# VectorE's half of the output product reads its row from SBUF instead of PSUM

**Profile.** One profiled execution on the slowest core, in us unless ns is written; L12 is line 12 of the kernel. 1 busy time (PEld: TensorE's weight loads), 2 busy tenths in 40 slices (PEclk: granted clock), 3 DMA queues, 4 the chain that ended last, 5 costly groups with the idle time before them and its releaser, 6 DMA issues.

```text
span 4246.2 us, 27496 instructions
## 1 busy us (share of the span) xinstructions
PE 3489.2 (82%) x9408; PEld 1626.6 (38%) x9408; DVE 3222.3 (76%) x2098; ACT 2017.0 (48%) x2105; POOL 3025.6 (71%) x1422
## 2 busy tenths in 40 slices
PE   5666666577998999587998997788999996899999
PEld 2222222245344334254343342363333332644443
DVE  5999899989888888989888889898888895100000
ACT  2434344354665657455755565455656553211111
POOL 3888788789888889798988898798899893000000
PEclk8777778788999999788999998898999998999999
DMA  2111111111232223112332232112222231012222
GB/s 80 56 45 45 44 45 65 51 36 57 100 98 97 97 94 107 61 40 70 106 108 83 99 117 84 41 63 84 95 99 95 99 107 36 23 52 75 76 77 69
DMA packets 79411, 316.26 MB, mean 74 GB/s; under 512 B 9244, under 2 KB 16284, under 8 KB 79272
## 3 DMA queue, kind: packets, MB, share of 16 engines
q1 hardware_dynamic: 79272, 314.51, 22.0%
HBM read 306.55 MB, written 7.93 MB: 74 GB/s over the span
## 4 chain that ended last, share of the span: by engine, by line
PE 36%; DVE 29%; ACT 17%; issue 9%; POOL 8%; DMA 0%; SPq 0%; DVEq 0%; POOLq 0%; ACTq 0%
DVE h L1022 18%; PE ps L1540 12%; PE ps L1561 10%; ACT ps L656 6%; DVE dbu L1007 5%; POOL h L515 5%; POOL acc L536 3%; ACT L656 3%; ACT hid L797 2%; PE ps L1258 2%; PE ps L1405 2%; PE ps L1437 2%; ACT L797 2%; PE ps L1458 2%; ACT L646 1%
## 5 line engine op out<-in xcount | busy, mean ns | idle before, releaser
L1022 DVE TENSOR_TENSOR_SCAN h<-ps,dbu 128x1024 f32<-128x1024 f32 x768 | 1756.1, 2287 | 201.7 <-ACT ps L656 153.1
L515 POOL TENSOR_TENSOR h<-h,cbc 128x1024 f32<-128x1024 f32 (+1 forms) x768 | 1523.6, 1989 | 427.1 <-DVE h L1022 425.4
L656 ACT ACTIVATE ps<-dt,ch 128x1024 f32<-128x1024 f32 x768 | 858.7, 1118 | 1426.8 <-DVE h L1022 1424.9
L536 POOL TENSOR_TENSOR acc<-acc,h 128x1024 f32<-128x1024 f32 x602 | 1426.5, 2383 | 92.0 <-DVE h L1034 59.9
L1561 PE MATMUL ps<-hid,ring 128*128 128x512 f32 x2304 | 1077.8, 608 | 2.2 <-DVE x L1165 2.2
L1540 PE MATMUL ps<-xln,ring 128*128 128x512 f32 x2304 | 1044.0, 597 | 27.2 <-ACT dt L646 19.6
L1007 DVE TENSOR_TENSOR dbu<-dtu,ps 128x1536 f32<-128x1536 f32 (+2 forms) x576 | 897.5, 1558 | 109.4 <-PE ps L1370 107.5
L1561 PEld LDWEIGHTS ps<-hid,ring 128*128 128x128 f32 x2304 | 447.1, 195 | 534.9 <-issue 496.3
L1540 PEld LDWEIGHTS ps<-xln,ring 128*128 128x128 f32 x2304 | 438.2, 191 | 549.5 <-issue 513.7
L1370 PE MATMUL ps<-bcs,sel 128*128 128x512 bf16 (+2 forms) x576 | 224.2, 389 | 299.4 <-DVE dbu L1007 187.6
L797 ACT ACTIVATE hid<-ps,b_sb 128x512 f32<-128x512 f32 x384 | 254.1, 686 | 442.9 <-PE ps L1540 441.1
(11 more groups left out here) (138 smaller groups left out, 2186.7 us busy)
## 6 DMA issues: line engine op xcount, KB each, us to landing
ring<-in_wpk SPq DMA_DIRECT2D x192, 768.0 KB, 4.3
cbc<-c_rows SPq DMA_DIRECT2D x256, 512.0 KB, 3.7
spare<-in_x SPq DMA_DIRECT2D x7, 1536.0 KB, 8.1
out<-x SPq DMA_DIRECT2D x4, 1536.0 KB, 6.8
ring<-qk_rows SPq DMA_DIRECT2D x4, 576.0 KB, 5.9
ring<-in_wqkv SPq DMA_DIRECT2D x4, 576.0 KB, 7.0
tmp<-in_gmat SPq DMA_DIRECT2D x4, 448.0 KB, 3.5
u<-in_x SPq DMA_DIRECT2D x1, 1536.0 KB, 7.9
```

What stands on the lines that cost most here:

```text
L515: pool.tensor_tensor(h[:, j, first:], h[:, j, first:], cbc[:, n % 2, first:], ALU.mult).then_inc(hc_done, 1)
L536: pool.tensor_tensor(acc[:, j, :], so_far[:, j, :], h[:, j, :], ALU.add).then_inc(acc_done, count)
L656: act.activation(banks(DA, 2), dt[:, k % 2, j, :], ACT.Exp, scale=nega[:, j, n + k * N:n + k * N + 1]).then_inc(da_done, 1)
L1022: dve.tensor_tensor_scan(rev(h[:, j, :], k), rev(banks(DA, 2), k), rev(dbu[:, n % 2, j, :], k), 0.0, ALU.mult, ALU.add).then_inc(scan_done, 1)
```

**Starting point.**

| what | value |
|---|---|
| time, median of 3 runs | 4246.68 us (4246.04 to 4249.31) |
| the profiled execution | 4248.31 us, span 4246.2 us |
| VectorE busy | 3222.3 us (76%) |
| GpSimd busy | 3025.6 us (71%) |
| TensorE busy | 3489.2 us (82%) |
| ScalarE busy | 2017.0 us (48%) |
| mean granted TensorE clock | 0.903 |
| VectorE's half product, line 1034 | x166, 189.4 us busy |
| GpSimd's product, line 515 | x768, 1523.6 us busy |
| GpSimd's sum, line 536 | x602, 1426.5 us busy |

**Reference program.**

```python
def step(h, inp):                       # over the 1024 positions
    dtt, ut, bt, ct = inp
    dA = jnp.exp(dtt[..., None] * A)
    h = h * dA + (dtt * ut)[..., None] * bt[:, :, None, :]
    y = jnp.einsum('bkdn,bkn->bkd', h, ct)
    return (h, y)
...
t = t + _L1_attn_ref(_ln_t(t), ...)
t = t + _L1_ffn_ref(_ln_t(t), ...)
```

**Modification.** VectorE's half product reads the first half of the C row from `cbc` in SBUF and waits for its DMA instead of for TensorE. The broadcast of the C row by TensorE and its uses of the row bank are gone. A new semaphore, `out_half`, counts the half products: GpSimd's sum waits for it, and so does the DMA that overwrites a buffer of `cbc`.

```diff
@@ count_uses
-                        others = [("c", b, k, n)] if halves(b, k, n) else []
+                        others = []
@@
+        def count_outputs():
+
+            at = [(b, k, n) for b in range(NB) for k in range(K) for n in range(N) if halves(b, k, n)]
+            return {place: i + 1 for i, place in enumerate(at)}
@@ c_row_load (sync)
                     sp.wait_ge(hc_done, (kk * N + (n - 1)) * CT)
+                    t = (b * K + k) * N + n - 2
+                    freed = t // (K * N), t // N % K, t % N
+                    if freed in outputs_to:
+                        sp.wait_ge(out_half, outputs_to[freed])
@@ total (gpsimd)
                 if j < halves(b, k, n):
-                    pool.wait_ge(*emptied(("c", b, k, n)))
+                    pool.wait_ge(out_half, outputs_to[b, k, n])
@@ outputs (vector)
-                use = "c", b, k, n
-                dve.wait_ge(*filled(use))
+                dve.wait_ge(c_full[n % 2], kk * (16 * N // 2) + 16 * (n // 2 + 1))
                 dve.wait_ge(scan_done, (kk * N + n) * CT + (CT + j))
                 t = h[:, 0:j, 0:HALF]
-                dve.tensor_tensor(t, t, banks(bank_of(use)).unsqueeze(1).broadcast_to([P, j, HALF]), ALU.mult
-                                  ).then_inc(emptied(use)[0], 1)
+                dve.tensor_tensor(t, t, cbc[:, n % 2, 0:HALF].unsqueeze(1).broadcast_to([P, j, HALF]), ALU.mult
+                                  ).then_inc(out_half, 1)
@@ between (tensor)
-            def c_half(b, k, n):
-
-                use = "c", b, k, n
-                pe.wait_ge(*may_fill(use))
-                pe.matmul(banks(bank_of(use)), one_row(N + n), bcs[:, k % 2, 0:HALF],
-                          start=True, stop=True).then_inc(filled(use)[0], 1)
-
-                if halves(b, k, n):
-                    c_half(b, k, n)
-                elif rows_at(b, k, n) is not None:
+                if rows_at(b, k, n) is not None:
                     make_rows(*following(b, k), rows_at(b, k, n))
```

More of the change, by code:

```diff
@@ L141, in build @@
         acc_turned = sem("acc_centred")
+        out_half = sem("output_half_multiplied")
         row_full = sem("row_bank_full")
@@ L343, in build @@
         uses = count_uses()
+        outputs_to = count_outputs()
         def rev(ap, k):
```

**Outcome.** New time over old: 1.0144, so slower.

| | time, median (range) | ratio to before, 95% interval |
|---|---|---|
| before | 4246.36 us (4245.67 to 4249.31) | |
| after | 4308.59 us (4305.69 to 4309.3) | 1.0144 [1.0129, 1.0159] |

What follows compares the result with a forecast made beforehand. VectorE's in-order loop was taken to set the pace, held up by ScalarE's decay. Longer product 190, less 80 in gaps, less 60 of TensorE's relief, gave about +50 us: 4295 us, range 4215 to 4370.

Steps and rivals of the forecast that it cites:

- takes turns with GpSimd, a whole instruction each: VectorE's all-SBUF half product and GpSimd's half product alternate, so the 1.22 us product becomes about 2.4 us.
- one such meeting in the trace before: VectorE's other all-SBUF product, issued at 2409.65 during GpSimd's product, took 2.03 us; alone it would be about 1.1.
- How much longer VectorE's product takes in all: VectorE's half products: 1.2 us x 142, more for 24 half-size ones, about 190 us of VectorE time added.
- How much of that falls into gaps of VectorE: Perhaps 80 us of VectorE's longer product falls where it would have waited for ScalarE.
- the relief of TensorE: 165 broadcasts (66.6 us) leave TensorE; expert matmuls and GELU come earlier, shortening scan waits: 40 to 70 us back.
- GpSimd's loop is hardly delayed more: GpSimd's sums wait for VectorE's half product anyway, so its loop loses hardly anything further.
- no new wait for data: Before VectorE's half product, the broadcast copy in SBUF lands well ahead of use.
- the side on which it ended: Whole kernel slower by over 0.2%, given chance 0.74.
- The strongest counter-case: VectorE's product stays near 1.2 us, GpSimd's slack pays, TensorE's relief reaches scans: about 4200 us; faster had chance 0.2.

**Why the prediction was right, and where it was not.**

The change moved the row that VectorE multiplies with from PSUM to SBUF and took the broadcast of that row off TensorE. 4295 us was predicted and 4308.6 us measured, against 4246.4 before.

**The main cause: VectorE's product now has all its operands in SBUF and takes turns with GpSimd, a whole instruction each.** That was predicted, from one such meeting in the trace before. With the operand alone changed (TensorE's broadcast kept) the kernel was 86 us slower than before (4333.65 against 4247.55 us). For two tiles the product takes 1.22 us when GpSimd is idle, as it did from PSUM, but 2.07 us on average; the median of all 166 is 2.32 us. With 151.3 us of other work added on VectorE alone, and the PSUM operand kept, the kernel was 68 us slower, so the longer time on VectorE is by itself enough for most of the loss. In one slot the product was issued at 2963.15 us while GpSimd's half product ran until 2964.39, and ended at 2965.47, 1.08 us behind it; in another it was GpSimd's next half product that was held, and two of them took 3.48 us instead of 2.59. The Trainium skill, page "SBUF — State Buffer", section "SBUF: two separate sides", says that VectorE and GpSimd share a pair of SBUF ports as an exclusive lock, that a VectorE operation with two SBUF inputs contends with a GpSimd operation that reads SBUF, and that whoever starts first has it for the whole instruction; the trace agrees, with 2.32 us against 1.22.

**How much longer VectorE's product takes in all: predicted 190 us, measured 151.3 us** (340.7 instead of 189.4 us for 166 products). The step assumed that each product of two tiles meets GpSimd's and takes about 2.4 us: 170 us for 142 of them, and 20 us for the 24 on one tile. Measured, the 142 grew by 121.3 us (294.4 instead of 173.1) and the 24 by 30.0 us (46.3 instead of 16.3). In a slot where VectorE had side work between scan and product, GpSimd had finished and waited, and the product took 1.22 us; in one where it came into GpSimd's first half product it took 1.72 us. The prediction took the step inputs `dtu<-dt,u` for about 1.1 us alone; the trace before has one at 2413.81 us with 1.19 us. Nothing in the sum rests on it.

**How much of that falls into gaps of VectorE: predicted 80 us.** In the run with the SBUF row alone, VectorE was busy 139.6 us longer (3361.9 against 3222.3 us) and the profiled execution 91.1 us longer (span 4337.3 against 4246.2 us), so some 49 us were absorbed. They were said to fall into waits for ScalarE; the scans' wait for it fell by 22 us (146.9 to 124.7), the rest came off other waits. These two terms were both too large and partly cancel: 190 - 80 = 110 us was the predicted price of the operand, 86 us the measured one. That the total came out within 14 us is in part luck, since the 60 us of the next term were too large as well.

**The step that failed: the relief of TensorE, freed of spreading the C row, was taken for 60 us (40 to 70).** Measured, it is 25 us, the difference between the kernel with the SBUF row alone (4333.65 us) and the changed kernel (4308.59 us). Taking the broadcast out while VectorE still read PSUM gave 12 us (4235.99 against 4247.55 us). The prediction expected most of the relief to turn into other waits, but still counted too much, and said that earlier expert matmuls would bring GELU, the decay and so the scans forward. With the broadcast out they did not: ScalarE waited 71.9 us for the expert matmuls before the GELU, 71.1 us before, and the scans' wait for ScalarE did not shrink (146.9 us before, 164.1 us then). TensorE's idle time before the fills of the row bank was 255.1 us before and 260.1 us there. The next fill waits for VectorE: in that run for the half product and for the step that reads the input row (`inputs`), in the changed kernel for `inputs` alone, and neither comes earlier because TensorE has less to do. What was given back came by another path: VectorE waited less for the rows that TensorE spreads. From the kernel with the SBUF row alone to the changed one its idle time before `inputs` fell from 60.3 to 44.4 us and before the half products from 22.2 to 11.8 us, while the scans' wait for ScalarE went from 124.7 to 120.5 us.

**A second step that failed: "GpSimd's loop is hardly delayed more".** Its sums waited 163.8 us for VectorE's product instead of 59.9 us, and its half-size products took 448.2 us instead of 419.6 us. About as large a delay given to GpSimd in the kernel before (149.8 us of added work) cost 36 us, though in part through VectorE, whose step inputs took 15.3 us longer; 151.3 us of added work on VectorE alone cost 68 us. So VectorE's longer product is the larger part of the loss. How much GpSimd's delay adds in the changed kernel is not shown: the scans wait 17.7 us for its sums there, less than the 26.4 us before, so it is mostly hidden behind VectorE's own delay. It comes to light when VectorE is relieved: with GpSimd's product on the second tile made to wait for VectorE's, 95 us came off VectorE's product and only 5 us off the kernel (4303.19 us), and the scans waited 50.9 us for GpSimd's sums.

**What held:** the turns and their size where the engines meet, no new wait for data (no DMA releases VectorE's product), and the side on which it ended. The strongest counter-case, that VectorE takes each turn and only GpSimd pays, did not occur in the changed kernel.

**What to carry to other kernels.**

When a VectorE operation beside a busy GpSimd has one operand in PSUM, moving that operand to SBUF can cost more than the transfer into PSUM did (here 86 us against 25): price it by whether GpSimd runs at the moment it is released, not by its duration alone. Two operations released by the same semaphore on these two engines meet unless one engine has other work first; here the median product took 2.32 us instead of 1.22. And before counting an engine's relief as time, find what releases its next piece of work: where that is the engine that paces the loop, most of the relief becomes idle time. Last, making one of two engines go first does not pay by itself: what the one saves, the other may lose in waits.

**What the runs showed of the hardware.**

- The operand's place alone did not change the product's duration at this size: 1.22 us for 128x1024 in f32 from PSUM (line 1034) and from SBUF with GpSimd idle (line 1044 at 2951.12 us).
- The scan reads one operand from PSUM and one from SBUF and kept its length beside GpSimd: 2286 ns before, 2285 ns after. A row maximum over 740 elements of one SBUF operand, added behind each half product of the kernel before, took 909 to 919 ns in all 166 cases, with GpSimd busy for as long as before (3026.9 against 3025.6 us). The Trainium skill, page "SBUF — State Buffer", section "Who interferes with whom", says that a VectorE operation with at most one SBUF input, outside its two-port modes, does not contend with GpSimd; both numbers agree.
- Shifting either engine raised the length of the other all-SBUF product, the step inputs `dtu<-dt,u`, which no run touched: 33 of them took 54.2 us before and 55.6 us in the changed kernel, 76.8 us when GpSimd's second product there waits for VectorE's, 69.5 us with an operation added on GpSimd in the kernel before, and 67.2 us with one added on VectorE.
